# Masked products for the second attention, one power per token in the router, shares spread from row halves

## The edit

In step 4 the biases of queries and keys become a 97th row of the weights, against a row of ones in `x2`. VectorE alone then writes both groups: one product of the repeated keys with a mask of partition halves, one of the repeated queries with a mask of heads. In the router GpSimd raises e to the difference of the second and the largest logit, one number per token, and VectorE builds the two shares from it; they are written twice, 64 columns apart, so that the turned shares lie in both halves of the partitions. The turn of the shares goes between hidden units 5 and 6, its copy from ScalarE to VectorE, and the spread's matmuls read 64 rows each, in alternate halves for the first six experts. Three dummies are issued ahead of the third piece of the first input, and three in step 12 go.

```diff
-START_FILL = 3
-FILL = {(0, 3): 2, (1, 3): 2, (0, 6): 4, (1, 6): 2, (0, 9): 8, (1, 9): 2, (0, 10): 1, (1, 10): 2, (1, 12): 3}
+START_FILL, PIECE_FILL = 3, 3
+FILL = {(0, 3): 2, (1, 3): 2, (0, 6): 4, (1, 6): 2, (0, 9): 8, (1, 9): 2, (0, 10): 1, (1, 10): 2}
+TURN_SHARES = 6
+SHARE_ROWS = 64 + E
...
-            n = min(SPREAD, E - i * SPREAD)
-            return copy(cb[:, i * SPREAD:i * SPREAD + n, :],
-                        spread_bank[i][:, 0:n * MC].rearrange("p (e n) -> p e n", e=n))
+            dst, n = (cb[:, i:2 * SPREAD:2, :], SPREAD) if i < 2 else (cb[:, 2 * SPREAD:E, :], E - 2 * SPREAD)
+            return copy(dst, spread_bank[i][:, 0:n * MC].rearrange("p (e n) -> p e n", e=n))
...
+                        if FIRST_CHUNKS.index(k) == 2:
+                            keep_busy(cs_bank, PIECE_FILL)
...
                 if k == 11:
                     pe.wait_ge(cmb_done, t + 1)
-                    tr(C[2][0:E, 0:TR], cmb[0:TR, t, :], TR).then_inc(cmbt_ps, 1)
+                    tr(C[2][0:SHARE_ROWS, 0:TR], cmb[0:TR, t, :, :].rearrange("p a n -> p (a n)")[:, 0:SHARE_ROWS], TR)\
+                        .then_inc(cmbt_ps, 1)
                 if k == 12:
                     pe.wait_ge(cmbt_sb, OT)
                     for e in range(E):
-                        i = e % SPREAD * MC
-                        last = mm(spread_bank[e // SPREAD][:, i:i + MC], pickt[:, e, :], cmbt[:, :], start=True, stop=True)
-                        if e % SPREAD == SPREAD - 1 or e == E - 1:
+                        i, place = (e % 2, e // 2) if e < 2 * SPREAD else (2, e - 2 * SPREAD)
+                        rows = HALF_ROWS[e % 2 if e < 2 * SPREAD else 0]
+                        last = mm(spread_bank[i][:, place * MC:(place + 1) * MC], pickt[rows, e, :], cmbt[rows, :], start=True, stop=True)
+                        if e in (2 * SPREAD - 2, 2 * SPREAD - 1, E - 1):
                             last.then_inc(cb_ps, 1)
...
-                    if j == 4:
-                        keep_busy(y_bank, GELU_FILL)
+                    if j == TURN_SHARES:
+                        for t in range(OT):
+                            chain(t, 11)
...
-                if k == 4:                                  # ScalarE, g = 0
-                    act.wait_ge(qk2_ps, NG * t + 1)
...
-                    for half, rows in enumerate(HALF_ROWS):
-                        nc.scalar.activation(kt2[rows, 0, images, half, :], keys[rows], ACT.Identity, bias=bk[rows, 0:1])\
-                            .then_inc(qk2_sb0, 1)
-                    for h in range(HU):
-                        nc.scalar.activation(qm2[:, 0, images, h, :], queries, ACT.Identity, bias=bq[:, 0, h:h + 1], scale=head[h])\
-                            .then_inc(qk2_sb0, 1)
...
-                    for half, rows in enumerate(HALF_ROWS):
-                        VE.tensor_scalar(kt2[rows, 1, images, half, :], keys[rows], bk[rows, 1:2], None, ALU.add).then_inc(qk2_sb1, 1)
-                    for h in range(HU):
-                        VE.tensor_scalar(qm2[:, 1, images, h, :], queries, head[h], bq[:, 1, h:h + 1], ALU.mult, ALU.add)\
-                            .then_inc(qk2_sb1, 1)
+                    dve.wait_ge(late_in, 16)
+                    for g in range(NG):
+                        dve.wait_ge(qk2_ps, NG * t + g + 1)
+                        keys, queries = [C[2 + g][:, i * OR:(i + 1) * OR].rearrange("p (b n) -> p b n", n=S).unsqueeze(2)
+                                         for i in range(2)]
+                        for dst, src, n, mask in ((kt2[:, g, images, :, :], keys, HALVES, half_mask),
+                                                  (qm2[:, g, images, :, :], queries, HU, head_mask)):
+                            VE.tensor_tensor(dst, src.to_broadcast([128, PER, n, S]),
+                                             mask.unsqueeze(1).unsqueeze(3).to_broadcast([128, PER, n, S]), ALU.mult)\
+                                .then_inc(qk2_sb, 1)
...
-                    VE.tensor_scalar(lsh[0:TR, t, :], lg[0:TR, t, 0:E], top8[0:TR, t, 0:1], None, ALU.subtract).then_inc(lsh_done, 1)
+                    VE.tensor_tensor(gap[0:TR, t:t + 1], top8[0:TR, t, 1:2], top8[0:TR, t, 0:1], ALU.subtract).then_inc(gap_done, 1)
...
                     st.done(VE.tensor_tensor(chosen[0:TR, t, :], lrep[0:TR, t, 0:E], lg[0:TR, t, 0:E], ALU.not_equal))
+                    st.wait()
+                    st.done(VE.scalar_tensor_tensor(best[0:TR, t, :], lg[0:TR, t, 0:E], top8[0:TR, t, 0:1], chosen[0:TR, t, :],
+                                                    ALU.is_equal, ALU.mult))
+                    st.wait()
+                    st.done(VE.tensor_tensor(second[0:TR, t, :], chosen[0:TR, t, :], best[0:TR, t, :], ALU.subtract))
                 if k == 11:
-                    dve.wait_ge(pe8_done, t + 1)
+                    dve.wait_ge(ratio_done, t + 1)
+                    st.done(VE.tensor_scalar(total[0:TR, t:t + 1], ratio[0:TR, t:t + 1], 1.0, None, ALU.add))
                     st.wait()
-                    st.done(VE.tensor_tensor(psel[0:TR, t, :], pe8[0:TR, t, :], chosen[0:TR, t, :], ALU.mult))
+                    st.done(VE.reciprocal(pinv1[0:TR, t:t + 1], total[0:TR, t:t + 1]))
+                    st.done(VE.scalar_tensor_tensor(weight[0:TR, t, :], second[0:TR, t, :], ratio[0:TR, t:t + 1], best[0:TR, t, :],
+                                                    ALU.mult, ALU.add))
                     st.wait()
-                    st.done(VE.tensor_reduce(psum1[0:TR, t:t + 1], psel[0:TR, t, :], axis=AX.X, op=ALU.add))
-                    st.wait()
-                    st.done(VE.reciprocal(pinv1[0:TR, t:t + 1], psum1[0:TR, t:t + 1]))
-                    st.wait()
-                    VE.tensor_scalar(cmb[0:TR, t, :], psel[0:TR, t, :], pinv1[0:TR, t:t + 1], None, ALU.mult).then_inc(cmb_done, 1)
+                    dve.wait_ge(cmb_zero, 1)
+                    VE.tensor_scalar(cmb[0:TR, t, :, 0:E], weight[0:TR, t, :].unsqueeze(1).to_broadcast([TR, 2, E]),
+                                     pinv1[0:TR, t:t + 1], None, ALU.mult).then_inc(cmb_done, 1)
                 if k == 12:
+                    dve.wait_ge(cmbt_zero, 1)
+                    for i in range(OT):
+                        dve.wait_ge(cmbt_ps, i + 1)
+                        VE.tensor_copy(cmbt[0:SHARE_ROWS, token_cols(i)], chain_bank[i][2][0:SHARE_ROWS, 0:TR]).then_inc(cmbt_sb, 1)
...
-                    G.tensor_tensor(pe8[0:TR, t, :], euler[0:TR, :].to_broadcast([TR, E]), lsh[0:TR, t, :], ALU.pow)\
-                        .then_inc(pe8_done, 1)
+                    G.tensor_tensor(ratio[0:TR, t:t + 1], euler[0:TR, :], gap[0:TR, t:t + 1], ALU.pow).then_inc(ratio_done, 1)
```

More of the change, by code:

```diff
@@ L90 @@
 WARM_UP = 7
-START_FILL = 3
-FILL = {(0, 3): 2, (1, 3): 2, (0, 6): 4, (1, 6): 2, (0, 9): 8, (1, 9): 2, (0, 10): 1, (1, 10): 2, (1, 12): 3}
+START_FILL, PIECE_FILL = 3, 3
+FILL = {(0, 3): 2, (1, 3): 2, (0, 6): 4, (1, 6): 2, (0, 9): 8, (1, 9): 2, (0, 10): 1, (1, 10): 2}
 MAX_FILL, SCALE_FILL = 1, 2
-GELU_FILL = 0
 LATE = [(0, 11), (1, 11), (1, 12)]
+TURN_SHARES = 6
+SHARE_ROWS = 64 + E
 EPS = 1e-5
@@ L145 @@
 C_W = C_SHIFT + S
-C_STACK = C_W + 1
+C_MASK = C_W + 1
+C_STACK = C_MASK + HALVES
 C_SEL = C_STACK + 64
@@ L151, with build @@
 ROW_W = D + OR
-def build(nc, first, pat_own, pat_oth, pos_own, pos_oth, b_row, consts_early, consts_late, wqk1, wv1, wproj1, bproj1, wqk2, bq2, bk2, wv2, bv2,
+def build(nc, first, pat_own, pat_oth, pos_own, pos_oth, b_row, consts_early, consts_late, wqk1, wv1, wproj1, bproj1, wqk2, wv2, bv2,
           wproj2, bproj2, affine, affine2, router, b_router, w1, w2, b1, b2, pick, out):
@@ L209, in build @@
         xn2 = sb("xn2", [OR, OT, D])
-        x2 = [sb("x2a", [KB, OWN_COLS]), sb("x2b", [KB, OWN_COLS])]
         qm2 = sb("qm2", [128, NG, OWN, HU, S])
@@ L215, in build @@
         lg = sb("lg", [OR, OT, 2 * E])
-        lsh = sb("lsh", [OR, OT, E])
         top8 = sb("top8", [OR, OT, 8])
@@ L220, in build @@
         chosen = sb("chosen", [OR, OT, E])
-        pe8 = sb("pe8", [OR, OT, E])
-        psel = sb("psel", [OR, OT, E])
-        psum1 = sb("psum1", [OR, OT])
+        gap, ratio, total = sb("gap", [OR, OT]), sb("ratio", [OR, OT]), sb("total", [OR, OT])
+        best, second, weight = [sb(n, [OR, OT, E]) for n in ("best", "second", "weight")]
         pinv1 = sb("pinv1", [OR, OT])
-        cmb = sb("cmb", [OR, OT, E])
+        cmb = sb("cmb", [OR, OT, 2, 64])
         yt = sb("yt", [128, KC, OWN_COLS])
@@ L234, in build @@
         kt2 = sb("kt2", [128, NG, OWN, HALVES, S])
+        x2 = [sb("x2a", [KB + 1, OWN_COLS]), sb("x2b", [KB, OWN_COLS])]
         cst = sb("cst", [128, C_COLS])
@@ L241, in build @@
         head = [cst[:, C_HEAD + h:C_HEAD + h + 1] for h in range(HU)]
+        head_mask, half_mask = cst[:, C_HEAD:C_HEAD + HU], cst[:, C_MASK:C_MASK + HALVES]
         stack = cst[:, C_STACK:C_STACK + 64]
@@ L246, in build @@
         cmbt = sb("cmbt", [128, MC])
```

(74 more changed lines are left out.)

## The computation

```python
x2 = _ln(x, ln1_g, ln1_b)
qkv = x2 @ in_proj_w.T + in_proj_b
q, k, v = jnp.split(qkv, 3, axis=-1)
scores = jnp.einsum('bqhd,bkhd->bhqk', q, k) / jnp.sqrt(jnp.float32(Dh))
attn = jax.nn.softmax(scores, axis=-1)
...
logits = xm @ router_w.T + router_b
probs = jax.nn.softmax(logits, axis=-1)
topw, topi = jax.lax.top_k(probs, K)              # K = 2
topw = topw / jnp.sum(topw, axis=-1, keepdims=True)
combine = jnp.zeros((T, E), xm.dtype).at[jnp.arange(T)[:, None], topi].add(topw)
for e in range(E):                                # E = 8
    h = jax.nn.gelu(xm @ w1[e] + b1[e], approximate=False)
    y = h @ w2[e] + b2[e]
    out = out + combine[:, e:e + 1] * y
```

## Where the time went without the edit

| what | value |
|---|---|
| time, median of 3 runs (lowest to highest) | 176.56 us (175.28 to 176.86) |
| the profiled execution's own time | 175.56 us |
| its span, slowest core | 173.7 us |
| busy: TensorE, VectorE, ScalarE, GpSimd | 95%, 54%, 42%, 31% |
| granted TensorE clock by core | 0.988 to 1.0 |
| score matmuls (L757), 128x76, 16 | 2.2 us busy |
| query and key matmuls (L746, L747), 128x76, 16 each | 106.96 to 110.67 us |
| GpSimd's power (L1347), 74x8, two | 1646 ns each |
| steps of VectorE in the router, 74x8 | 155 to 227 ns each |
| first eight hidden units (L822), 48 matmuls | 125.45 to 129.04 us |
| wait of the start's chain for the own position rows | 2.85 to 9.86 us |

### One profiled run, no edit

One profiled execution on the slowest core, in us unless ns is written; L12 is line 12 of the kernel. 1 busy time (PEld: TensorE's weight loads), 2 busy tenths in 40 slices (PEclk: granted clock), 3 DMA queues, 4 the chain that ended last, 5 costly groups with the idle time before them and its releaser, 6 DMA issues.

```text
span 173.7 us, 6335 instructions; the slowest of 8 cores (172.1 to 173.7 us)
## 1 busy us (share of the span) xinstructions
PE 164.8 (95%) x2708; PEld 145.9 (84%) x2708; DVE 93.8 (54%) x318; ACT 73.4 (42%) x204; POOL 53.1 (31%) x103
## 2 busy tenths in 40 slices
PE   6799999999999999999999998999999999999982
PEld 5478989977988778689999987878879999999882
DVE  0026446792992987976666636874555344332311
ACT  2001358437256485543333344646464244433320
POOL 8235333152341341435666608101560000000000
PEclk9999999999999999999999999999999999999999
DMA  5999998999500000000000019993000000000001
GB/s 105 210 293 318 292 177 207 252 302 344 210 0 2 4 0 0 4 4 6 0 0 0 0 57 345 262 295 140 0 0 6 0 6 0 4 0 4 0 4 26
DMA packets 7534, 16.83 MB, mean 97 GB/s; under 512 B 1665, under 2 KB 3546, under 8 KB 7514
## 3 DMA queue, kind: packets, MB, share of 16 engines
q1 hardware_dynamic: 7396, 16.49, 33.4%
q10 hardware_dynamic: 118, 0.06, 0.1%
HBM read 16.43 MB, written 0.11 MB: 95 GB/s over the span
## 4 chain that ended last, share of the span: by engine, by line
PE 70%; DVE 13%; POOL 4%; DMA 4%; issue 3%; ACT 2%; POOLq 1%; SPq 1%; DVEq 0%; ACTq 0%
PE ps L675 14%; PE ps L838 11%; PE ps L822 10%; PE ps L533 7%; PE ps L582 6%; PE ps L563 5%; PE ps L564 4%; DMA own_pos_sb<-pos_own 4%; PE ps L594 2%; PE ps L502 2%; DVE ex_sb L1065 1%; POOLq L156 1%; PE ps L506 1%; PE ps L802 1%; PE ps L693 1%
## 5 line engine op out<-in xcount | busy, mean ns | idle before, releaser
L1007 ACT ACTIVATE ht_sb<-ps,b1t_sb 128x148 f32<-128x148 f32 x48 | 15.8, 380 | 21.9 <-PE ps L822 18.8
L1250 DVE TENSOR_TENSOR ht_sb<-ht_sb,cb_sb 128x148 f32<-128x148 f32 x48 | 13.3, 312 | 20.0 <-ACT ht_sb L1007 19.7
L822 PE MATMUL ps<-xm_sb,w1t_sb 64*128 64x148 f32 x288 | 20.7, 292 | 0.1
L822 PEld LDWEIGHTS ps<-xm_sb,w1t_sb 64*128 64x128 f32 x288 | 18.7, 187 | 1.7 <-issue 1.4
L838 PE MATMUL ps<-ht_sb,w2t_sb 128*64 128x148 f32 x288 | 19.9, 291 | 0.0
L838 PEld LDWEIGHTS ps<-ht_sb,w2t_sb 128*64 128x64 f32 x288 | 17.9, 137 | 0.9 <-issue 0.9
L1281 POOL TENSOR_TENSOR ex_sb<-ex_sb,rz_sb 114x304 f32<-114x304 f32 (+1 forms) x18 | 11.6, 645 | 22.0 <-DVE rz_sb L1076 22.0
L1322 POOL TENSOR_TENSOR v_sb<-x_sb,cst_sb 128x228 f32<-128x228 f32 x24 | 14.4, 633 | 11.0 <-PE ps L675 11.0
L533 PE MATMUL ps<-first_in_sb,pt_oth_sb 128*126 128x192 f32 x96 | 17.2, 328 | 0.0
L533 PEld LDWEIGHTS ps<-first_in_sb,pt_oth_sb 128*126 128x126 f32 x96 | 15.5, 188 | 1.0 <-issue 0.9
L582 PEld LDWEIGHTS ps<-kt_sb,qm_sb 128*114 128x114 f32 x128 | 14.0, 180 | 1.5 <-issue 1.0
(11 more groups left out here) (171 smaller groups left out, 273.1 us busy)
## 6 DMA issues: line engine op xcount, KB each, us to landing
w1t_sb<-w SPq DMA_DIRECT2D x8, 576.0 KB, 11.5
w2t_sb<-w SPq DMA_DIRECT2D x8, 576.0 KB, 6.7
pt_oth_sb<-pat_oth SPq DMA_DIRECT2D x8, 378.0 KB, 10.8
wqk_sb<-wqk SPq DMA_DIRECT2D x4, 192.0 KB, 7.9
pickt_sb<-pick SPq DMA_DIRECT2D x1, 512.0 KB
first_in_sb<-first SPq DMA_DIRECT2D x1, 402.0 KB, 6.5
wv_sb<-wv SPq DMA_DIRECT2D x4, 72.0 KB
wproj_sb<-wproj SPq DMA_DIRECT2D x1, 288.0 KB
```

The lines of the kernel that those rows point to most:

```text
L822: last = mm(h_bank[hidden_bank(j + i)][:, 0:MC], w1t[rows, e, f // 2, c, :], xm[rows, c, :], start=(c == 0), stop=(c == KC - 1))
L1007: nc.scalar.activation(ht[:, j % RING, :], h_bank[hidden_bank(j)][:, 0:MC], ACT.Gelu, bias=b1t[:, e, f:f + 1])\
L1250: VE.tensor_tensor(ht[:, j % RING, :], ht[:, j % RING, :], cb[:, j // FC, :], ALU.mult).then_inc(hc_done, 1)
```

## A guess before measuring

VectorE was taken to set the order where the change acts, with TensorE behind it. Second attention 0.6 us plus spread 0.7 us made 1.3 us gained, so 175.2 us, range 173.9 to 176.8.

## Measured

Faster: a run takes 1.5% less time than it did.

The change made the kernel faster: 174.03 us median of 5 runs against 176.56 us, ratio 0.9854 with a 95% interval of 0.9812 to 0.9896, so about 2.6 us (1.8 to 3.3). The comparisons leave out runs in which a die was disturbed or the time lay over 1.5% above the kernel's fastest, and for that a ratio can differ from that of two medians.

The account below looks back on a forecast made before the run.

Parts of the forecast that it names:

- Second attention, 0.6 us: Second attention: masked products mostly fit between TensorE's groups; first row maximum starts near 111.7 instead of 112.31, 0.6 us gained.
- The spread, 0.7 us: Router's spread on TensorE: of 16 matmuls at 64 rows twelve pair, four cannot; 1.35 us, 0.7 us gained.
- The shares 0.2 us earlier: Router on VectorE: no stop for GpSimd's power, two more 0.2 us steps per tile; last share near 129.25, not 129.45.
- the spread begun "as before": Router on TensorE: waits for shares, does units 6 and 7 in the dummies' place, reaches the spread near 130.4, as before.
- The dummies at the third piece and the loads left out: Start: both lie beside its path, which goes over the position rows; nothing gained.
- The strongest way to the other side: Second attention: repeated operands take twice the estimate, maximum starts 1.3 us later, unit 6's wait eats the spread's gain: 177.8 us.

## Afterwards

### Why the prediction was right in direction and too small

The main cause of the outcome: 1.99 us of work left the path of the cores between the second attention's residual sum and the output, 0.72 us in the second attention and 1.27 us in the router, of which 1.16 us is the spread of the shares from 64-row halves. The kernel with the masked products alone showed the first (16.27 to 15.55 us from the residual sum to the attention's output), the kernel with the router's part alone the second (50.85 to 49.58 us from there to the last output sum), the kernel with the spread over all rows again the third (49.58 to 50.74 us). The other 0.6 us of the measured 2.6 lie within the interval (1.8 to 3.3 us); whether the dummies bring some of it is open.

The prediction said 175.2 us from 0.6 + 0.7 us; 174.03 us was measured, near the lower end of the stated range (173.9), and within 1% was given 0.61 while it became 1.5%. Three terms were too small: 0.12 us in the second attention, 0.26 us at the spread, and 0.31 us by which the spread began earlier; these are the 0.69 us between 1.3 and 1.99.

- *Second attention, 0.6 us.* Right in mechanism and nearly in size: 0.72 us. Each pair of masked products took 0.6 to 0.7 us as estimated (107.61 to 108.21 us, 110.02 to 110.64 us), and the maximum waits for the score matmuls as said. These took 0.81 us, not the 0.9 that eight at 0.11 us make.
- *The spread, 0.7 us.* This term was mis-sized: it measured 0.96 us from the start of the spread to the end of the six hidden units behind it. The prediction took 0.07 us for each of twelve paired matmuls and the old pace for the last four, 1.35 us; its 0.7 us comes out against 2.02 us for the old spread, while the 2.18 us that it named would give 0.8. The pace was right: the twelve went at 0.063 us each, the last four at 0.126 us as before, 1.26 us in all. The Trainium skill, "TensorEngine Tiling (Array Packing)", section "Theoretical Speedup", gives up to 2 times for a contraction of 64 rows or fewer; the twelve agree with it, 0.063 us instead of 0.126. What the prediction put at nothing is the end of the spread: before, 0.20 us passed between its 128-row matmuls and the 64-row ones of the hidden units, and after the change, with 64 rows on both sides, they follow at pace. With the spread over all rows again such 0.20 us stood at both of its ends.
- *The shares 0.2 us earlier, the spread begun "as before".* This step missed: the first matmul of the spread started 5.41 us behind the first step on the logits and not 5.72, 0.31 us earlier. The prediction counted 0.2 us for each of four more steps on VectorE, two per tile, and had it busy for 4.7 us from the logits to the last share; before it was 4.9 us, of which 0.97 us were waits for the power. It took 4.3 us, so the four steps cost 0.4 us and not 0.8. In the trace, steps that do not need the result ahead of them overlap with it: from one tile's share to the next, four steps took 0.64 us where four took 0.81 before, and the weight starts 0.08 us before the reciprocal ends. The Trainium skill, "VectorE: DVE Perf Modes", section "The DRAIN you can't avoid", says that a next operation that is not held starts earlier; the start of the weight agrees. So the last share's step began 0.58 us earlier. Of this 0.27 us went to hidden units 6 and 7, which take longer than the dummies in whose place they stand: from the end of the last share to the spread it is 1.10 instead of 0.83 us.
- *The dummies at the third piece and the loads left out: "nothing".* Not refuted. With the dummies alone the kernel's ratio to before was 1.0028 (0.9987 to 1.0069); without them the changed kernel stayed at 0.9912 (0.988 to 0.9943). What the dummies do change, the clock, the prediction did not see. The loads were not left out alone.
- *The strongest way to the other side*, repeated operands at twice the cost, did not come: 0.38 us for 128x228, as with dense operands (0.39 us).

### What to carry to other kernels

The operand of small matmuls with few live rows is worth copying into both halves of the partitions, so that successive matmuls alternate between them, above all where 64-row matmuls stand on either side: it took 1.16 us off a spread of sixteen here, 0.76 us from twelve that pair and 0.20 us at each end, for one wider copy that lay off the path. Where an engine's small per-slice steps stand between two stages, fold the bias into the matmul and write all slices with one masked product over a repeated operand. And read a gain of 1% from a stretch that agrees across cores before trusting a median over the slowest core, whose start varied by 1.7 us in a single execution.

### What the hardware showed beside

The granted clock fell to 0.50 on single cores, in the start and near 76 us, in executions that are otherwise alike. In the profiled execution of the kernel with the masks alone, four of eight cores showed this near 76 us while TensorE was busy in nearly all of the time; the slowest of them (length, busy us of PE, PEld, DVE, ACT and POOL, then PEclk, DMA share and GB/s):

```profile
72.00:76.00 4.00, 3.88 (x146) 3.11 (x148) 2.81 (x9) 1.67 (x6) 1.77 (x3) 0.97 0.02 4
76.00:78.00 2.00, 2.00 (x32) 1.74 (x30) 1.63 (x9) 0.86 (x2) 0.12 (x1) 0.50 0.02 4
78.00:82.00 4.00, 4.00 (x128) 4.00 (x124) 2.78 (x8) 0.28 (x1) 2.41 (x4) 0.50 0.02 4
82.00:86.00 4.00, 4.00 (x201) 3.91 (x197) 1.85 (x7) 1.25 (x5) 2.21 (x4) 0.92 0.00 0
```

From the first own sum to the second attention's first residual sum it is 94.28 us, against 91.92 to 91.96 on three cores of the same execution whose clock stayed up there: such a fall costs 2.3 us. Of the cores in the compared runs, 7 of 192 had a mean clock of 0.985 or less in the three kernels with dummies ahead of the third piece, and 132 of 600 in the five without, though only 3 of 40 in one of these, with the router's part alone. In the start, TensorE of one core stood still for 1.61 us without the dummies and its clock then fell to 0.50; after the change five of eight cores stood still for 1.61 us ahead of the same step, and the clock stayed at 1.00 from 14 to 18 us. So what lets a core fall in one execution and not in another stays open, and with it why three dummies at 6.7 us bear on a fall near 76 us.
